# Vision tower kernel: the first image is fetched behind all eight weight pieces, and ScalarE's opening work is reordered

## Chip, cores and metric

One core of one Trainium2 chip. The metric is the device time of one execution in microseconds (us), lower is better.

## The reference, cut to what matters

```
h = tokenizer(x)            # 64 images of 3x224x224: the image and four copies shifted by
                            # one pixel, patches of 16x16 (14x14 = 196 of them, 3840 terms),
                            # layer norm over the terms, times W (3840 x 192), plus b
h = concat(cls_tok, h)      # 197 tokens of 192
h = h + attention(layernorm(h))   # 12 heads of 16, rotary embedding, softmax
h = h + experts(layernorm(h))     # 8 experts of width 768, top 1, a capacity per expert
```

All arrays are f32. The layer norm of the tokenizer has a gain gamma per term, and W is multiplied by it; the mean and the variance over the 3840 terms are taken per patch.

## The kernel before, in words

**Data.** A pixel that occurs in several of the five shifted copies is fetched once. The distinct pixels of a patch lie on KP = 121 partitions and in KT = 8 columns k. An image is a tile `xb` of 121 rows, each 8 x 196 f32 (6,272 bytes, 741 KB in all). For W the kernel forms, per partition and column, the sum over the up to five places of a pixel of gamma times the row of W: the product with the first place by ScalarE (`first_shift(k)`, L481 to L484), and four folds on top by VectorE (L911 to L918), over 97 partitions. The raw weights `wr` come in eight pieces, one per column k, of 96 partitions and 360 KB; what lies on the other partitions is fetched ahead of them.

**Precision.** Products run in f16 with a high and a low half: a high half is a rounded copy made by ScalarE, a low half is what is left, made by VectorE or GpSimd. This holds for the pixels (`xs`) and for the weights (`wfs`).

**The stages of the opening.** Nothing of a loop runs until these are through, for image 0 and the weights:
- SyncE (`sp`) issues all loads in program order on one queue: the gains (L266, L267), constants (L268, L269), the rest of the weights (L271, L272), weight pieces 0 to 3 (L275), image 0 (L278), weight pieces 4 to 7, the tokenizer's bias `brow0` on all partitions (L281, 96 KB), and then the attention weights `wstage` (L285 to L289). It then waits for the semaphore `mem` (L290), which GpSimd raises when its memsets are done (L324 to L339), and issues the remaining loads, with the one of image 1 last (L307).
- ScalarE (`act`), L503 to L514: first products of pieces 0 to 3; the high half of image 0 (L508); first products of pieces 4 to 7; the squares of image 0 (L511); then the high halves of the weights, in two halves of four columns (L491, each behind its centring).
- VectorE (`dve`): the folds of all pieces (L917); the low half of the first four pixel columns (L920); with the sum over the partitions, which TensorE makes (L647), the centring of the weights in two halves (L925); the low halves of the weights (L931); the bias (L935).
- GpSimd (`pool`): the memsets; the low half of the last four pixel columns (L349, behind the high half); three sums over the squares (L357, L359, L361).
- TensorE (`pe`): the bias sums of each piece (L641), and of each folded piece the sum over partitions (L647); then in step -1 the embedding of image 0, four groups of 12 matmuls (L712), of which the first wants the low halves `low0` and `xs_lo0` and the second `low1` and `xs_lo1`; then the column of the squares (L720). The matmuls of the attention weights (L661, L662) stand behind it.

**The steps.** `run_images` lets each engine run `step(s)` for s = -1 to 67; step s embeds image s + 1 and carries four other images through the later stages, in an order written out by hand at the end of each engine's `step`. What stands between step -1 and step 0 is the preparation of the attention weights. When the last image is through, the expert stage begins. All waits are semaphores written by hand; `PREP` lists the counts of the preparation in the order in which VectorE counts them up.

The code that the change and the steps touch:

Of the kernel before, what the change touches and what calls it, by code (L numbers as in the profile page):

```python
# [14 lines left out]
ALU, ACT, AX = mybir.AluOpType, mybir.ActivationFunctionType, mybir.AxisListType  # L15

P = 128
IMAGES, SIDE, PATCH, CH = 64, 14, 16, 3
PATCHES = SIDE * SIDE
# [4 lines left out]
FULL, EVEN = 97, 96  # L24
KP, KT, SHIFTS = 121, 8, 5
# [28 lines left out]
def after(*steps):  # L54

    done, total = {}, 0
    for s in steps:
        name, n = s if isinstance(s, tuple) else (s, 1)
        total += n
        done[name] = total  # L60
    return done
# [8 lines left out]
PREP = after("wz", "ones", "near", "std1", "idh", "trih", "code", "mult", *[(f"fold{k}", SHIFTS - 1) for k in range(KT)], "centre0", "centre1", "low0", "low1",  # L70
             "brow", "ps7", ("wcent", 4), ("wot", 2), "wst1", "wst3", "wst3b", ("wfold", 2))
# [3 lines left out]
def starts(s):  # L75

    return isinstance(s, int) and s < 0
# [20 lines left out]
def build(nc, xt, wraw, graw, braw, tokb, cls, wqkv, bqkv, wout, bout, wsw, bsw, w1, b1, w2, b2, consts, consts3, out):  # L98
    ctx = ExitStack()
    with ctx:  # L100
        sb = lambda name, shape, dt=F32: area.enter_context(nc.sbuf_tensor(name, shape, dt))
        area = ctx
        S = Sems(nc, ctx)
# [12 lines left out]
        xb = sb("xb", [KP, 2, KT, GT])  # L116
        xsq = sb("xsq", [KP, KT, GT])
# [4 lines left out]
        ones = sb("ones", [P, P])  # L122
        wfs = sb("wfs", [KP, 2, KT, D + 1], F16)
        xs = sb("xs", [KP, 2, KT, GT], F16)
        brow = sb("brow", [P, D])
        brow0 = sb("brow0", [P, D])
        xst = sb("xst", [P, 2, 4, 2])
# [137 lines left out]
        def _(sp):  # L265
# [8 lines left out]
            def embedding(k):  # L274
                sp.dma_start(wr[0:EVEN, k, :, :], wraw[0:EVEN, k, :, :]).then_inc(S[f"w_in{k}"], 16)  # L275
            for k in range(KT // 2):
                embedding(k)
            sp.dma_start(xb[:, 0, :, 0:PATCHES], xt[0:1, :, :, :].rearrange("g p k t -> (g p) k t")).then_inc(S["x_in0"], 16)  # L278
            for k in range(KT // 2, KT):
                embedding(k)  # L280
            sp.dma_start(brow0[:, :], tokb.partition_broadcast(P)).then_inc(S["tb_in"], 16)  # L281

            sp.wait_ge(S["prep"], PREP["wz"])
            for at, c, n, w, b in ((0, 0, 2 * D, wqkv, bqkv), (W_V, 2 * D, D, wqkv, bqkv), (W_SW, 0, EXPERTS, wsw, None)):
# [190 lines left out]

        @block.scalar
        def _(act):
            act.wait_ge(S["g_in"], 32)
            act.wait_ge(S["w_rest"], 32)

            def first_shift(k):  # L481

                act.wait_ge(S[f"w_in{k}"], 16)
                act.activation(wf[:, k, 0:D], wr[:, k, 0, :], ACT.Copy, scale=gb[:, 0, k, 0:1]).then_inc(S["first"], 1)  # L484

            def embedding_high():

                for k in range(2):
                    at = slice(KT // 2 * k, KT // 2 * (k + 1))
                    act.wait_ge(S["prep"], PREP[f"centre{k}"])  # L490
                    act.activation(wfs[:, 0, at, :], wf[:, at, :], ACT.Copy, scale=SCALE).then_inc(S["wfs_hi"], 1)  # L491
# [9 lines left out]
            def step(s, p, half):  # L501
                (a, b, m, c, d), (on_a, on_b, on_m, on_c, on_d) = images_of(s)
                if starts(s):  # L503
                    for k in range(KT // 2):
                        first_shift(k)
                    act.wait_ge(S["zero"], 3)
                    act.wait_ge(S["x_in0"], 16)
                    act.activation(xs[:, 0, :, 0:PATCHES], xb[:, 0, :, 0:PATCHES], ACT.Copy).then_inc(S["xs_hi"], 1)  # L508
                    for k in range(KT // 2, KT):
                        first_shift(k)  # L510
                    act.activation(xsq[:, :, 0:PATCHES], xb[:, 0, :, 0:PATCHES], ACT.Square).then_inc(S["sq"], 1)  # L511
                    act.wait_ge(S["mem"], 1)
                    embedding_high()
                    return  # L514

                def pixels_high():
# [109 lines left out]
                context_turned()  # L626
                maxima_high()
            run_images(act, step, weights_high)

        @block.tensor  # L630
# [268 lines left out]
        def _(dve):  # L899
# [11 lines left out]
            for k in range(KT):  # L911
                dve.wait_ge(S[f"w_in{k}"], 16)
                dve.wait_ge(S["first"], k + 1)
                for n in range(1, SHIFTS):
                    if n > 1:
                        dve.wait_ge(S["prep"], PREP[f"fold{k}"] - SHIFTS + n)
                    dve.scalar_tensor_tensor(out=wf[0:FULL, k, 0:D], in0=wr[0:FULL, k, n, :], scalar=gb[0:FULL, 0, k, n:n + 1], in1=wf[0:FULL, k, 0:D],  # L917
                                             op0=ALU.mult, op1=ALU.add).then_inc(S["prep"], 1)  # L918
            dve.wait_ge(S["xs_hi"], 1)
            dve.tensor_tensor(xs[:, 1, 0:KT // 2, 0:PATCHES], xb[:, 0, 0:KT // 2, 0:PATCHES], xs[:, 0, 0:KT // 2, 0:PATCHES], ALU.subtract).then_inc(S["xs_lo0"], 1)  # L920
            dve.wait_ge(S["prep_ps"], PREP_PS["gs"])
            dve.wait_ge(S["prep"], PREP[f"fold{KT - 1}"])
            for k in range(2):
                at = slice(KT // 2 * k, KT // 2 * (k + 1))
                dve.scalar_tensor_tensor(out=wf[:, at, 0:D], in0=ps[0:KP, 7, 0:D].unsqueeze(1).broadcast_to([KP, KT // 2, D]),  # L925
                                         scalar=cst[0:KP, C_CENTRE:C_CENTRE + 1], in1=wf[:, at, 0:D], op0=ALU.mult, op1=ALU.add).then_inc(S["prep"], 1)
            for k in range(2):
                at = slice(KT // 2 * k, KT // 2 * (k + 1))
                dve.wait_ge(S["wfs_hi"], k + 1)
                dve.wait_ge(S["prep"], PREP[f"centre{k}"])  # L930
                dve.scalar_tensor_tensor(out=wfs[:, 1, at, :], in0=wf[:, at, :], scalar=SCALE, in1=wfs[:, 0, at, :],  # L931
                                         op0=ALU.mult, op1=ALU.subtract).then_inc(S["prep"], 1)
            dve.wait_ge(S["prep_ps"], PREP_PS["bw"])
            dve.wait_ge(S["tb_in"], 16)
            dve.tensor_tensor(brow[:, :], ps[:, 4, 0:D], brow0[:, :], ALU.add).then_inc(S["prep"], 1)  # L935
            dve.memset(ps[:, 7, :], 0.0).then_inc(S["prep"], 1)
            dve.wait_ge(S["prep"], PREP["ps7"])
# [787 lines left out]
```

## Time and profile before

| | |
|---|---|
| time, median of 3 runs | 1884.48 us (1883.96 to 1885.46) |
| the profiled execution, its own time | 1885.9 us |
| span of the profiled execution | 1884.1 us |
| mean granted TensorE clock | 0.943 |
| busy: TensorE, VectorE, GpSimd, ScalarE | 88%, 77%, 72%, 68% of the span |
| start of the first embedding matmul (L712) | 36.28 us |
| data moved by DMA | 118.78 MB |

The span runs from the first to the last instruction; the time of the execution also holds what lies around them. The engines are PE (TensorE, with PEld for its weight loads), DVE (VectorE), ACT (ScalarE), POOL (GpSimd) and SP (SyncE; SPq is its queue of DMA issues). A row of a timeline gives the start, the length, the instruction with its line, output and inputs, and, where the engine was idle ahead of it, how long and what ended this. Rows with x2 or more are runs of the same instruction merged into one, with the length from the first start to the last end.

### The profile page before, as it was taken

The page shows a single profiled execution, that of the slowest core. Times are in us where ns is not written, and L with a number is a line of the kernel's source. Part 1 is how long each engine was busy: PE and PEld are TensorE (multiplying, and loading weights), DVE is VectorE, ACT ScalarE, POOL GpSimd, SP SyncE. Part 2 cuts the span into 40 slices and gives each one's busy share as a digit, 9 for nine tenths or more (in the row PEclk, how much of TensorE's full clock was granted, in tenths as well). Part 3 has the DMA queues.
Part 4 walks back from the last instruction along what each step waited for, and adds up shares of the span by engine and source line. Part 5 has one row for each costly group of instructions (what it writes and reads, how often), then busy time and mean ns, then how long its engine had stood idle before and what let it go on. Part 6 is the DMA issues. An engine that isn't in the chain of part 4 may idle for free. (4 is left out here: it accounts for less than half of the span.)

```text
span 1884.1 us, 64783 instructions
## 1 busy us (share of the span) xinstructions
PE 1650.8 (88%) x19502; PEld 1277.5 (68%) x19503; DVE 1456.5 (77%) x4070; ACT 1281.1 (68%) x2417; POOL 1352.6 (72%) x2419
## 2 busy tenths in 40 slices
PE   6489999999999999999999999998622799999998
PEld 5357666676766767666676766765412689999997
DVE  5578888888888888888888888887358566666664
ACT  2367777777777777777777777775324567777774
POOL 5547777777777777777877777774258677777775
PEclk9689999999999999999999999998655899999999
DMA  6222222223222222222223222220074221111110
GB/s 142 55 47 54 72 59 60 69 52 76 53 63 66 57 72 52 71 58 61 68 52 76 52 67 62 58 54 21 14 177 128 53 59 54 55 54 51 53 56 21
DMA packets 132746, 118.78 MB, mean 63 GB/s; under 512 B 11600, under 2 KB 126143, under 8 KB 132683
## 3 DMA queue, kind: packets, MB, share of 16 engines
q1 hardware_dynamic: 121067, 98.38, 21.8%
q0 software_dynamic: 11616, 19.61, 3.0%
q8 instruction: 34, 0.56, 0.1%
q14 instruction: 29, 0.24, 0.0%
HBM read 86.81 MB, written 35.59 MB: 65 GB/s over the span
## 5 line engine op out<-in xcount | busy, mean ns | idle before, releaser
L1038 DVE TENSOR_REDUCE mx<-ps 128x4 f32<-128x788 f32 x384 | 374.9, 976 | 32.1 <-PE ps L820 19.1
L554 ACT ACTIVATE pt<-ps 128x788 f32<-128x788 f32 x384 | 317.9, 828 | 86.7 <-PE ps L740 86.5
L712 PE MATMUL ps<-wfs,xs 121*128 121x193 f16 x3072 | 307.5, 251 | 2.0 <-issue 1.9
L712 PEld LDWEIGHTS ps<-wfs,xs 121*128 121x128 f16 x3072 | 253.5, 99 | 33.9 <-issue 32.7
L1580 DVE TENSOR_TENSOR hl<-hf,hh 128x512 f16<-128x512 f32 x171 | 119.1, 696 | 147.6 <-ACT hh L1375 147.6
L1455 PE MATMUL ps<-xt,w1s 128*128 128x256 f16 x1710 | 198.7, 275 | 2.2 <-issue 2.2
L1346 POOL DMA_INDIRECT out_dram<-orow,xr x114 | 150.3, 1318 | 65.2 <-issue 51.6
L686 PE MATMUL ps<-wst,t 128*128 128x384 f16 (+1 forms) x1280 | 193.8, 290 | 3.4 <-DVE rb L1045 3.4
L755 PE MATMUL ps<-pt,va 128*32 128x197 f32 (+1 forms) x3072 | 170.2, 339 | 19.2 <-ACT pt L554 18.8
L740 PE MATMUL ps<-q2t,kms 64*128 64x197 f16 x1536 | 133.4, 250 | 56.5 <-ACT pt L554 53.9
L1455 PEld LDWEIGHTS ps<-xt,w1s 128*128 x1710 | 164.8, 98 | 24.1 <-issue 3.6
L1471 PE MATMUL ps<-w2s,hh 128*128 x1368 | 180.5, 246 | 0.0
L1370 ACT ACTIVATE hf<-ps 128x512 f32<-128x512 f32 x171 | 100.4, 587 | 108.5 <-PE ps L1455 108.5
L693 PE MATMUL ps<-idh,qks 128*128 128x128 f16 (+1 forms) x2304 | 165.9, 210 | 3.4 <-POOL qks L428 2.9
L1471 PE MATMUL ps<-w2s,hl 128*128 x684 | 168.3, 246 | 0.0
L457 POOL DMA_INDIRECT records<-rec,idx x128 | 133.0, 1039 | 35.1 <-issue 31.9
L693 PEld LDWEIGHTS ps<-idh,qks 128*128 128x128 f16 (+1 forms) x2304 | 121.6, 99 | 49.6 <-issue 27.0
L820 PE MATMUL ps<-kms,qt 64*128 64x197 f16 x1536 | 133.6, 252 | 10.8 <-DVE mx L1038 9.0
L428 POOL TENSOR_TENSOR qks<-qk,qks 128x192 f16<-128x192 f32 x256 | 135.4, 550 | 7.5 <-ACT qks L584 7.5
L740 PEld LDWEIGHTS ps<-q2t,kms 64*128 64x128 f16 x1536 | 48.3, 94 | 134.5 <-issue 76.4
L1471 PEld LDWEIGHTS ps<-w2s,hh 128*128 128x128 f16 x1368 | 126.3, 97 | 9.1 <-issue 0.2
L584 ACT ACTIVATE qks<-qk 128x384 f16<-128x384 f32 x128 | 66.4, 519 | 93.4 <-DVE qk L1055 93.4
(249 smaller groups left out, 4158.6 us busy)
## 6 DMA issues: line engine op xcount, KB each, us to landing
xb<-in_xt_dram SPq DMA_DIRECT2D x64, 741.1 KB
xr<-records SPq DMA_DIRECT2D x57, 196.0 KB, 2.5
hp<-hx SPq DMA_DIRECT2D x64, 96.0 KB
hr<-hp SPq DMA_DIRECT2D x64, 96.0 KB
f<-in_L_ffn_w_dram SPq DMA_DIRECT2D x8, 576.0 KB
hp<-hx SPq DMA_DIRECT2D x64, 51.0 KB
hr<-hp SPq DMA_DIRECT2D x64, 51.0 KB
f<-in_L_ffn_w_dram SPq DMA_DIRECT2D x8, 384.0 KB
```

What stands on the lines that cost most here:

```text
L428: pool.tensor_tensor(qks[:, 1 - p, t, HEADS * w:HEADS * (w + 1), 1 + w, :], src[:, w, :, :], hi[:, w, :, :], ALU.subtract).then_inc(S["qk_ ...
L554: act.activation(pt[:, :, 2 * u:2 * u + 2, :].rearrange("p k c n -> p c k n"), ps[:, 2:4, 0:2 * TOK].rearrange("p c (k n) -> p c k n", k=2 ...
L686: last = pe.matmul(o, t1[:, q, a, t * P:(t + 1) * P], wst[:, w, c:c + n], start=(i == 0), stop=(i == 4))
L693: last = pe.transpose(half[:, i, t * P:t * P + n], qks[0:n, q, t, h:h + 2, :, :].rearrange("p h s r -> p (h s r)"), idh[0:n, 0:n])
L712: last = pe.matmul(ps[:, 6, t * 256:t * 256 + D + 1], xs[:, a, k, t * P:(t + 1) * P], wfs[:, w, k, :], start=(k == 0 and j == 0), stop=(k ...
L740: last = pe.matmul(ps[:, 2 + i, kt * TOK:(kt + 1) * TOK], kms[r, 1 - p, u, kt * P:(kt + 1) * P], q2t[r, u, 0:TOK], start=True, stop=True)
L755: last = pe.matmul(ps[32 * i:32 * i + 32, 5, 0:TOK], va[0:n, 1 - p, kt, 4 * g + i, :], pt[0:n, kt, 4 * g + i, :], start=(kt == 0), stop=(k ...
L820: last = pe.matmul(ps[:, i, q * TOK:(q + 1) * TOK], qt[r, u, q * P:(q + 1) * P], kms[r, p, u, 0:TOK], start=True, stop=True)
L1038: dve.tensor_reduce(mx[:, :, 2 * u:2 * u + 2].rearrange("p q i -> p i q"), ps[:, 0:2, 0:2 * TOK].rearrange("p i (q n) -> p i q n", q=2), A ...
L1346: pool.indirect_dma_start(out, bass.IndirectOffsetOnAxis(ap=xr[:, o, t, REC - 1:REC].bitcast(U32), axis=0), orow[:, p, t, :], None, bounds ...
L1455: last = pe.matmul(ps[:, 1 + 3 * p + f // 2, (f % 2) * PT:(f % 2 + 1) * PT], w1s[:, bass.ds(e, 1), w * FF + f * P:w * FF + (f + 1) * P], x ...
L1471: last = pe.matmul(y, a[:, 1 - p, at:at + P], w2s[:, bass.ds(e, 1), (2 * f + w) * D:(2 * f + w + 1) * D], start=False, stop=(f == FT - 1 a ...
```

## The change

The image of the first step is fetched after all eight weight pieces and after the bias, in two pieces of 9 and of 112 rows; the piece of 9 rows shares the semaphore of the bias. ScalarE runs one small activation on two columns as soon as the ones are set, makes all eight first products, then the high half of the pixels, then the high halves of the weights and only then the squares. VectorE makes the low half of its four pixel columns behind the low halves of the weights, no longer ahead of the centring. EVEN is 96 and KP is 121.

```diff
@@ SyncE @@
             for k in range(KT // 2):
                 embedding(k)
-            sp.dma_start(xb[:, 0, :, 0:PATCHES], xt[0:1, :, :, :].rearrange("g p k t -> (g p) k t")).then_inc(S["x_in0"], 16)
+            sp.dma_start(brow0[:, :], tokb.partition_broadcast(P)).then_inc(S["tb_in"], 16)
             for k in range(KT // 2, KT):
                 embedding(k)
-            sp.dma_start(brow0[:, :], tokb.partition_broadcast(P)).then_inc(S["tb_in"], 16)
+            for at, name in ((slice(EVEN + 16, KP), "tb_in"), (slice(0, EVEN + 16), "x_in0")):
+                sp.dma_start(xb[at, 0, :, 0:PATCHES], xt[0:1, at, :, :].rearrange("g p k t -> (g p) k t")).then_inc(S[name], 16)
@@ ScalarE @@
         def _(act):
+            act.wait_ge(S["prep"], PREP["ones"])
+            act.activation(xst[:, 0, 0, :], ones[:, 0:2], ACT.Copy)
             act.wait_ge(S["g_in"], 32)
             act.wait_ge(S["w_rest"], 32)
...
                 if starts(s):
-                    for k in range(KT // 2):
+                    for k in range(KT):
                         first_shift(k)
                     act.wait_ge(S["zero"], 3)
+                    act.wait_ge(S["tb_in"], 32)
                     act.wait_ge(S["x_in0"], 16)
                     act.activation(xs[:, 0, :, 0:PATCHES], xb[:, 0, :, 0:PATCHES], ACT.Copy).then_inc(S["xs_hi"], 1)
-                    for k in range(KT // 2, KT):
-                        first_shift(k)
-                    act.activation(xsq[:, :, 0:PATCHES], xb[:, 0, :, 0:PATCHES], ACT.Square).then_inc(S["sq"], 1)
                     act.wait_ge(S["mem"], 1)
                     embedding_high()
+                    act.activation(xsq[:, :, 0:PATCHES], xb[:, 0, :, 0:PATCHES], ACT.Square).then_inc(S["sq"], 1)
                     return
@@ VectorE @@
-            dve.wait_ge(S["xs_hi"], 1)
-            dve.tensor_tensor(xs[:, 1, 0:KT // 2, 0:PATCHES], xb[:, 0, 0:KT // 2, 0:PATCHES], xs[:, 0, 0:KT // 2, 0:PATCHES], ALU.subtract).then_inc(S["xs_lo0"], 1)
             dve.wait_ge(S["prep_ps"], PREP_PS["gs"])
             dve.wait_ge(S["prep"], PREP[f"fold{KT - 1}"])
...
                 dve.scalar_tensor_tensor(out=wfs[:, 1, at, :], in0=wf[:, at, :], scalar=SCALE, in1=wfs[:, 0, at, :],
                                          op0=ALU.mult, op1=ALU.subtract).then_inc(S["prep"], 1)
+            dve.wait_ge(S["xs_hi"], 1)
+            dve.tensor_tensor(xs[:, 1, 0:KT // 2, 0:PATCHES], xb[:, 0, 0:KT // 2, 0:PATCHES], xs[:, 0, 0:KT // 2, 0:PATCHES], ALU.subtract).then_inc(S["xs_lo0"], 1)
             dve.wait_ge(S["prep_ps"], PREP_PS["bw"])
-            dve.wait_ge(S["tb_in"], 16)
+            dve.wait_ge(S["tb_in"], 32)
             dve.tensor_tensor(brow[:, :], ps[:, 4, 0:D], brow0[:, :], ALU.add).then_inc(S["prep"], 1)
```

## Rows read from the trace of the kernel before

**Rows 1.** The page: busy us by engine; TensorE's granted clock in 40 slices, in tenths
```profile
PE 1650.8 (88%) x19502; PEld 1277.5 (68%) x19503; DVE 1456.5 (77%) x4070; ACT 1281.1 (68%) x2417; POOL 1352.6 (72%) x2419
...
PEclk9689999999999999999999999998655899999999
```

**Rows 2.** Windows: us, PE, PEld, DVE, ACT, POOL busy, PEclk, DMA share, GB/s
```profile
12.00:20.00 8.00, 7.33 (x37) 7.04 (x36) 5.10 (x13) 1.35 (x3) 7.94 (x12) 1.00 1.07 202
...
48.00:50.50 2.50, 0.00 (x0) 0.00 (x0) 2.24 (x6) 2.50 (x2) 0.00 (x0) 0.65 0.76 180
...
300.00:1200.00 900.00, 847.15 (x10813) 616.19 (x10812) 787.04 (x2312) 688.80 (x1340) 695.63 (x1251) 1.00 0.25 62
```

**Rows 3.** Timeline of ScalarE: start us, us, what, [idle before <-releaser]
```profile
8.67 1.28 ACT L484 ACT_TABLE_LOAD   x1 [8.67 <-DMA wr<-in_wr_dram]
...
12.86 0.46 ACT L484 ACTIVATE wf<-wr,gb 121x192 f32<-121x192 f32 x1 [0.70 <-DMA wr<-in_wr_dram]
19.27 1.51 ACT L508 ACTIVATE xs<-xb 121x1568 f16<-121x1568 f32 x1 [5.96 <-DMA xb<-in_xt_dram]
...
25.51 0.46 ACT L484 ACTIVATE wf<-wr,gb 121x192 f32<-121x192 f32 x1 [1.27 <-DMA wr<-in_wr_dram]
25.87 1.50 ACT L511 ACTIVATE xsq<-xb 121x1568 f32<-121x1568 f32 x1
34.38 1.71 ACT L491 ACTIVATE wfs<-wf 121x772 f16<-121x772 f32 x2 [7.01 <-DVE wf L925]
```

**Rows 4.** Timeline of VectorE
```profile
10.55 6.86 DVE L917 SCALAR_TENSOR_TENSOR wf<-wr,gb,wf 97x192 f32<-97x192 f32 x16 [5.87 <-ACT wf L484]
21.45 10.72 DVE L917 SCALAR_TENSOR_TENSOR wf<-wr,gb,wf 97x192 f32<-97x192 f32 x16 [4.03 <-ACT wf L484]
32.09 0.97 DVE L920 TENSOR_TENSOR xs<-xb,xs 121x784 f16<-121x784 f32 x1
33.27 1.94 DVE L925 SCALAR_TENSOR_TENSOR wf<-ps,cst,wf 121x768 f32<-121x768 f32 x2 [0.21 <-PE ps L647]
35.26 1.84 DVE L931 SCALAR_TENSOR_TENSOR wfs<-wf,wfs 121x772 f16<-121x772 f32 x2
```

**Rows 5.** Timeline of TensorE
```profile
32.22 1.01 PE L647 MATMUL ps<-wf,ones 121*128 121x192 f32 x2 [2.08 <-DVE wf L917]
...
36.28 5.26 PE L712 MATMUL ps<-wfs,xs 121*128 121x193 f16 x48
...
59.40 5.62 PE L712 MATMUL ps<-wfs,xs 121*128 121x193 f16 x48 [0.96 <-issue]
```

**Rows 6.** Timeline of GpSimd
```profile
21.24 1.66 POOL L349 TENSOR_TENSOR xs<-xb,xs 121x784 f16<-121x784 f32 x1 [0.30 <-POOL tokn L337]
27.45 1.83 POOL L357 TENSOR_TENSOR xsq<-xsq 121x784 f32<-121x784 f32 x1 [4.54 <-ACT xsq L511]
```

**Rows 7.** Timeline of VectorE beside GpSimd's operations on two tensors
```profile
27.45 2.04 DVE L917 SCALAR_TENSOR_TENSOR wf<-wr,gb,wf 97x192 f32<-97x192 f32 x1
...
70.28 0.55 DVE L1055 TENSOR_TENSOR qk<-ra,rb 128x384 f32<-128x384 f32 x1
70.75 3.74 DVE L1138 SCALAR_TENSOR_TENSOR s<-hx,rstd,s 128x192 f16<-128x192 f32 x2
...
316.03 0.55 DVE L1044 TENSOR_TENSOR ra<-ps,cst 128x384 f32<-128x384 f32 x1
```

**Rows 8.** Timeline of GpSimd beside two of these
```profile
70.38 1.98 POOL L349 TENSOR_TENSOR xs<-xb,xs 121x784 f16<-121x784 f32 x1
...
315.39 1.85 POOL L357 TENSOR_TENSOR xsq<-xsq 121x784 f32<-121x784 f32 x1
```

**Rows 9.** Timeline of SyncE: the last issues ahead of its wait, and after it
```profile
17.42 2.17 SPq L287 DMA_DIRECT2D wstage<-in_L_ffn_switch_w_dram  x2
21.04 0.23 SPq L293 DMA_DIRECT2D hx<-in_cls_tok_dram  x1
```

**Rows 10.** Windows, columns as in rows 2: the first part of image 1's embedding
```profile
59.40:62.50 3.10, 3.10 (x21) 2.90 (x22) 0.00 (x0) 1.30 (x1) 0.00 (x0) 0.52 0.00 0
```

## The prediction, made before the changed kernel was built or run

> **What bounds the kernel now.** I read the page first: TensorE is busy for 88% of the span, and its clock is low in the first slices [rows 1]. The windows then show where: from 300 to 1200 us TensorE is busy for 847 of 900 us, at a full clock [rows 2]. The change touches nothing in there, so the question is one of the opening alone: the embedding of image 0 begins at 36.28 us, and how much earlier or later it begins is what all 64 images, and the experts behind them, inherit. Then I read the opening engine by engine.
>
> ScalarE [rows 3]: the first weight piece has landed at 8.67 us, a table load of 1.28 follows, the fourth piece starts at 12.86, the image's pixels at 19.27, the last piece at 25.51. So the image stands in the middle of the weights and costs them 6.4 us (19.27 - 12.86), where three pieces before it took 1.40 each ((12.86 - 8.67) / 3) and the four behind it 1.56 each ((25.51 - 19.27) / 4). VectorE [rows 4]: sixteen folds take 6.86 us (0.43 each), then it is idle for 4.03, and the other sixteen take 10.72. Behind them stand the pixels' low half (0.97), the centring (1.94) and the weights' low halves (1.84), which let TensorE begin at 36.28 [rows 5].
>
> Why are the last folds slow? GpSimd's subtraction of pixels and its sums of squares run there [rows 6]. A fold that stands beside the 1.83 us sum takes 2.04 us instead of 0.43. At 70.75 two operations on tensors in SBUF take 3.74 together; there GpSimd had asked at 70.38 (1.98 us instead of 1.66, as it waited), while VectorE worked from 70.28 to 70.83, and got its turn ahead of the VectorE operation that followed without a gap. One with a PSUM operand, at 316.03, keeps its 0.55 beside a GpSimd operation of 1.85 [rows 7, 8]. So the two engines hold each other up where VectorE reads two SBUF tensors, and who asked first goes first.
>
> **The change, part by part.**
> - Table load ahead: a 2-column activation on ScalarE at some 1.6 us takes the load of 1.28 out of the path at 8.67; ScalarE is idle until then [rows 3], so its own cost is nothing, and without that idleness it would be 1.28 plus a small operation. VectorE's first fold moves from 10.55 to 9.28.
> - Weights in one stretch: 32 folds of 0.43 are 13.7 us, so they end at 23.0 if no piece is late. The last piece lands at 12.86 + 4 x 1.40 = 18.5 to 12.86 + 4 x 1.56 = 19.1, and is wanted at 21.3, so none is. No GpSimd work on two tensors can begin before the image is there. The sum over partitions on TensorE takes 0.5 to 1.01, the first centring half 1.0: ready at 24.7, the second at 25.6.
> - Image behind the weights: brow0 and the image, 837 KB (857 kB), follow at 19.1. The rate of 12 to 20 us, with both kinds of transfer, is 202 GB/s; an image fetched alone at 48 us gets 180 [rows 2]: 4.2 to 4.8 us. Taken is 202, as the new pieces lie more evenly: X = 19.1 + 4.2 = 23.3 for the start of the rounding. Lower bound: 18.5 + 857 kB at the 263 GB/s which the first weight pieces imply (360 KB in 1.40) = 18.5 + 3.3 = 21.8. Upper bound: today weights and image together are there at 25.51; brow0 behind them adds 0.5 at the outside, so 26.0.
> - Three edits to the queue of SyncE: brow0 is moved ahead of four pieces, which costs them 0.5 us of data in nobody's way; the image past four pieces; and one more issue of about 1 us. SyncE ends its weight issues at 19.6 and waits until 21.04 for GpSimd's memsets [rows 9], which hides it; without that cover all later loads would start 1 us later, and the first use of one of them is behind the first embedding.
> - ScalarE's new order: rounding X to X + 1.51 (23.3 to 24.8), the weights' high halves 1.71 (to 26.5), squares 1.50 (to 28.0). Moving the squares back costs nothing at first: the first of their three sums takes 1.83 on GpSimd, the others have half and a quarter of its elements, and all are wanted only at the end of the embedding.
> - GpSimd subtracts its half of the pixels from 24.9 to 26.55. VectorE's first low half is ready to run at 25.6 and is held; a held operation ends about 0.2 before its own length behind GpSimd's end (27.45 + 1.83 = 29.28, the fold at 29.49 of length 0.43), so at 27.3. The second ends at 28.2.
> - The pixels' low half now stands last on VectorE. The squares end at 28.0, so GpSimd asks for its first sum while the second low half still runs, and by the case at 70.38 it goes first: 28.2 to 30.0. The pixels' low half ends at 30.0 + 0.75 = 30.8, and TensorE begins there. That is 5.5 us before 36.28.
> - The clock. TensorE has nothing to do from about 25.5 to 30.8, where now it works on sums from 32.22 up to the embedding. The embedding takes 5.26 now; that of image 1, started after a pause, ran at a mean grant of 0.52 up to 62.5 and took 5.62 [rows 5, 10]. All at 1.2 GHz it would take 48 x 0.15 = 7.1 (21 matmuls in 3.1 us). So the new one costs between 0.3 below (its clock comes back sooner after the start) and 1.8 over the present; taken 1.0, as it starts without the bias work ahead of it.
> - Behind it (variance, hx, the weights of the attention) the order is unchanged, and its loads lie behind by more than 5 us, so the rest moves by 5.5 - 1.0 = 4.5 us.
>
> The profiled execution has 1885.9 us (span 1884.1 and 1.8 around it), 1.4 above the median of 1884.48. The sum gives 1881.4 for it and **1880.0** against the median.
>
> A rule beside the row on the image's rate: it is 0.76 of the DMA engines that work while the 121 rows are fetched alone [rows 2]. The Trainium skill (DMA: Bandwidth & Descriptors, Why a DMA increments its semaphore by 16 and not by 1) says that a copy runs on the largest number up to 16 that divides its outer size: 11 for 121 rows, 16 for 112, 9 for 9. The row lies above 11/16 = 0.69, so it does not quite agree; by the rule, an estimate, the image's 6.4 us would be 4.4 and X 0.7 later than mine, the gain 3.8.
>
> **The rivals.**
> 1. Image early. If X is below 23.1, GpSimd asks only after VectorE's last operation has begun, for the high halves can't start before the centring at 24.7. Then low halves end by 27.5 to 27.9 and the pixels' low half at 28.4 to 28.8: a gain of 7.5 to 7.9, less 1.0 for the clock: 1878.0. For it: the pace of 1.40; against it: the 202 GB/s from 12 us on.
> 2. X as forecast, but VectorE keeps its turn. The embedding starts at X + 6.1 = 29.4: 6.9 - 1.0, 1878.6. Against it stands the case at 70.38. The Trainium skill (GPSIMD Engine Reference, Specifications) speaks of contention with VectorE instructions that have two SBUF inputs; by that rule both low halves and the pixels are open to it, and the centring is not, as in the rows.
> 3. The gain is lost again: the clock comes back late and again in the next low stretches of the first images (PEclk is 6 in the second slice of 47 us and 8 in the third) [rows 1], or X lies near 25: 30.8 + 1.7 = 32.5, less 1.8 and another 1 to 2: 1882.5 to 1884.5.
> 4. Slower: the fetch of 9 rows runs on one DMA engine. An image alone moves at 180 / 12 = 15 GB/s per engine [rows 2], so 9 rows of 6.3 kB are 3.8 us on it, ahead of its share of the other rows. From the upper bound, 26.0 + 3.6 = 29.6, the embedding starts at 37.1, 0.8 later than now, and 1.8 of clock: 1887.1. It decides from X = 27.8 on. Against it: the 6.3 kB rows are nine separate pieces, and 121 rows do spread.
>
> That the image still lands at 19.27 is no case: the weights behind it now land behind it, so the queue is served in order [rows 3].
>
> **How the numbers follow.** The forecast has 0.42, rival 1 0.30, rival 2 0.06, rival 3 0.17, rival 4 0.05. The forecast's own spread (X 23.1 to 24.5, clock -0.3 to 1.8) is 1.4 to 6 us of gain. Leaving out the tails of rivals 1, 3 and 4 gives 1877.0 to 1884.0. A measurement tells 0.2%, 3.8 us, from no change. The forecast lies above it by little, so six in ten of it count as faster: 0.25 + 0.29 + 0.06 = 0.60. Same: 0.17 of it, 0.16 of rival 3 and remainders, 0.35; slower: 0.05.
>
> **What would show it.** In the changed profile: the table load at about 2 us and the first fold at 9.3; 32 folds at 0.43 without a pause, ended at 23.0; the rounding at 23.3; the first low half at some 1.7 us instead of 0.96; the pixels' low half at about 2.5 instead of 0.97, beside the first sum of squares; the first embedding at 30.8 with a length of 5.6 to 7.1. The forecast is wrong if the pixels' low half isn't held, if X lies outside 22 to 26, if folds are late for a piece, or if the embedding's start doesn't carry to image 1 and on.

## The result, and the profile after

The changed kernel takes 1881.74 us (median of 13 runs, 1879.21 to 1883.58); the kernel before, on the same chip, 1885.90 (13 runs, 1883.96 to 1888.31). The ratio is 0.9975 with a 95% interval of 0.9968 to 0.9983, that is 4.7 us less, between 3.2 and 6.0. The forecast was 1880.0, which is 4.5 us less than the 1884.48 of the three runs known then; its range, 1877.0 to 1884.0, holds the time. The profiled execution has a span of 1881.8 us and took 1883.58 as a whole, the slowest of the 13. So it shows only 2.3 us less than the profiled execution of before (1885.9), not 4.7.

ScalarE in the changed kernel, timeline of the opening:

```profile
0.71 1.28 ACT L480 ACT_TABLE_LOAD   x1 [0.71 <-PEq L1652]
2.01 0.20 ACT L480 ACTIVATE xst<-ones 128x2 f32<-128x2 f32 x1
9.82 0.46 ACT L487 ACTIVATE wf<-wr,gb 121x192 f32<-121x192 f32 x1 [7.61 <-DMA wr<-in_wr_dram]
...
14.18 0.46 ACT L487 ACTIVATE wf<-wr,gb 121x192 f32<-121x192 f32 x1 [0.84 <-DMA wr<-in_wr_dram]
16.25 0.45 ACT L487 ACTIVATE wf<-wr,gb 121x192 f32<-121x192 f32 x1 [1.62 <-DMA wr<-in_wr_dram]
...
20.42 0.45 ACT L487 ACTIVATE wf<-wr,gb 121x192 f32<-121x192 f32 x1 [0.97 <-DMA wr<-in_wr_dram]
24.15 1.51 ACT L512 ACTIVATE xs<-xb 121x1568 f16<-121x1568 f32 x1 [3.27 <-DMA xb<-in_xt_dram]
28.11 1.71 ACT L494 ACTIVATE wfs<-wf 121x772 f16<-121x772 f32 x2 [2.46 <-DVE wf L925]
29.73 1.49 ACT L515 ACTIVATE xsq<-xb 121x1568 f32<-121x1568 f32 x1
```

The table load is out of the way, the eight pieces come without a hole, and the image follows at 24.15. But the first piece lands at 9.82, where it landed at 8.67 before [rows 3]. That is not the change: a second profile of the kernel before has it at 9.92, and the nine of the edited kernels below have it between 8.78 and 9.58. So I count from the first landing below, "L + ...", where L is the time of that landing in the profile in question. The image's rounding to its high half starts at L + 14.3 (forecast: 23.3 - 8.67 = 14.6).

VectorE, timeline:

```profile
10.42 13.63 DVE L919 SCALAR_TENSOR_TENSOR wf<-wr,gb,wf 97x192 f32<-97x192 f32 x32 [5.05 <-ACT wf L487]
27.00 1.94 DVE L925 SCALAR_TENSOR_TENSOR wf<-ps,cst,wf 121x768 f32<-121x768 f32 x2 [2.95 <-PE ps L649]
28.99 1.83 DVE L931 SCALAR_TENSOR_TENSOR wfs<-wf,wfs 121x772 f16<-121x772 f32 x2
30.75 0.97 DVE L934 TENSOR_TENSOR xs<-xb,xs 121x784 f16<-121x784 f32 x1
```

All 32 folds take 13.63 us, as forecast (13.7); in [rows 4] the second sixteen alone took 10.72. Then VectorE waits 2.95 us, for TensorE's sum over the partitions. Why is it late? TensorE, timeline (the trace shows each f32 matmul as two records, so x10 is the five bias sums of one piece and x20 those of two):

```profile
9.84 6.37 PE L643 MATMUL ps<-wr,gb 121*128 121x192 f32 x20 [9.84 <-DMA wr<-in_wr_dram]
...
24.19 1.79 PE L643 MATMUL ps<-wr,gb 121*128 121x192 f32 x10
25.82 1.14 PE L649 MATMUL ps<-wf,ones 121*128 121x192 f32 x6
26.80 1.79 PE L643 MATMUL ps<-wr,gb 121*128 121x192 f32 x10
31.86 5.84 PE L714 MATMUL ps<-wfs,xs 121*128 121x193 f16 x48 [3.27 <-DVE xs L934]
```

The last fold is done at 24.05, but the bias sums of piece 6 stand ahead in TensorE's program and end at 25.8; then three folded pieces are summed in one go (x6). TensorE has no hole from the first landing on: it needs 6.37 us for the bias sums of the first two pieces and then 1.95 us for the bias sums of a piece and a folded sum, where VectorE needs 1.70 (13.63 / 8).

GpSimd, timeline:

```profile
25.74 1.67 POOL L350 TENSOR_TENSOR xs<-xb,xs 121x784 f16<-121x784 f32 x1 [4.71 <-ACT xs L512]
31.30 2.11 POOL L358 TENSOR_TENSOR xsq<-xsq 121x784 f32<-121x784 f32 x1 [3.89 <-ACT xsq L515]
33.49 1.01 POOL L360 TENSOR_TENSOR xsq<-xsq 121x392 f32<-121x392 f32 x1
34.58 0.60 POOL L362 TENSOR_TENSOR xss<-xsq 121x196 f32<-121x196 f32 x1
```

Its subtraction is over at 27.4, before the first low half can start at 28.99, so nothing is held there; and this time the pixels' low half (30.75) is ahead of the first sum of squares, which is the one that waits (2.11 instead of 1.83 in [rows 6]). The embedding starts at 31.86, L + 22.0; before it was L + 27.6 (36.28 - 8.67), and L + 27.2 in the second profile of that kernel. The windows show the granted clock in the last column but two:

```profile
28.60:31.80 3.20, 0.00 (x0) 0.00 (x0) 3.15 (x5) 2.61 (x3) 0.50 (x1) 1.00 0.77 156
32.00:34.00 2.00, 2.00 (x19) 1.92 (x18) 0.48 (x1) 0.00 (x0) 1.92 (x2) 0.69 0.36 76
34.00:36.00 2.00, 2.00 (x14) 1.87 (x13) 0.00 (x0) 0.00 (x0) 1.10 (x2) 0.50 0.00 0
36.00:38.00 2.00, 2.00 (x24) 1.98 (x22) 0.00 (x0) 0.00 (x0) 0.00 (x0) 0.96 0.00 0
```

TensorE was idle for 3.27 us, then its clock went to 1.2 GHz (0.50 in the column) about a microsecond after the embedding had begun. The embedding took 5.84 us, where 4.20 is possible (below). How the gain carries is seen in when the finished patches of an image are written (start of the write of hx):

```profile
39.59 0.74 DVE L1020 SCALAR_TENSOR_TENSOR hx<-ps,xst,brow 128x192 f32<-128x192 f32 x2 [0.84 <-POOL xst L367]
...
63.69 0.74 DVE L1020 SCALAR_TENSOR_TENSOR hx<-ps,xst,brow 128x192 f32<-128x192 f32 x2 [0.81 <-POOL xst L367]
...
1277.98 0.74 DVE L1020 SCALAR_TENSOR_TENSOR hx<-ps,xst,brow 128x192 f32<-128x192 f32 x2 [0.32 <-POOL xst L367]
```

The profile of before has 43.44, 66.79 and 1280.04 there: a lead of 3.85 us at image 0, 3.10 at image 1 and 2.06 at image 63. Between images 0 and 1 it shrinks by what the embedding of image 1 takes longer, 6.34 us here against 5.62 in [rows 5], in both with a stretch at the low clock. But the second profile of the kernel before (b0 below) has 43.19, 67.53 and 1281.90, and 6.62 for that embedding. Against it the lead is 3.60, 3.84 and 3.92, and doesn't shrink. Two profiles of one and the same kernel differ by 1.86 us at image 63, so one pair of profiles can't tell how much of the lead is lost on the way.

### The profile page after: what moved, and what is told of

Read it like the earlier page. It is cut to its first block and busy times, and to the rows that moved or that the text cites. A ratio compares the mean times of both kernels' runs of the same rounds, so it can differ in the third digit from the quotient of the medians.

```text
span 1881.8 us, 64785 instructions
## 1 busy us (share of the span) xinstructions
PE 1648.0 (88%) x19502; PEld 1275.7 (68%) x19503; DVE 1454.7 (77%) x4070; ACT 1282.1 (68%) x2418; POOL 1354.1 (72%) x2419
## 5 line engine op out<-in xcount | busy, mean ns | idle before, releaser
L757 PE MATMUL ps<-pt,va 128*32 128x197 f32 (+1 forms) x3072 | 170.2, 339 | 19.4 <-ACT pt L556 19.3
```

The lines of the kernel that those rows point to most:

```text
L757: last = pe.matmul(ps[32 * i:32 * i + 32, 5, 0:TOK], va[0:n, 1 - p, kt, 4 * g + i, :], pt[0:n, kt, 4 * g + i, :], start=(kt == 0), stop=(k ...
```

## The experiments

Ten kernels ran. All but the first are edits of the changed kernel. **Theory A:** the engines' own queues set the start now: TensorE's bias sums delay the centring. **Theory B:** landings and folds set it. **Theory C**, in e5's expectation, is on how the gain divides. **Theory D:** GpSimd and VectorE hold each other up where VectorE reads two SBUF tensors, who asked first goes first. What the two hold in turn is called the port below.

| | bias sums of the first two pieces | centring starts at L + | from there to the embedding | embedding starts at L + | embedding takes | median us | ratio to before (95%) |
|---|---|---|---|---|---|---|---|
| before, two profiles | 6.39, 6.67 | 24.6, 24.2 | 3.01, 3.01 | 27.6, 27.2 | 5.26, 4.21 | 1885.90 | 1 |
| the change | 6.37 | 17.2 | 4.86 | 22.0 | 5.84 | 1881.74 | 0.9975 (0.9968 to 0.9983) |
| e1, bias sums behind | 6.74 | 16.0 | 4.86 | 20.9 | 4.20 | 1882.26 | 0.9974 (0.9965 to 0.9983) |
| e2, no early table load | 6.35 | 17.2 | 4.85 | 22.0 | 5.84 | 1881.96 | 0.9975 (0.9966 to 0.9984) |
| e3, pixels' low half ahead | 6.60 | 17.4 | 3.01 | 20.4 | 4.21 | 1878.49 | 0.9961 (0.9947 to 0.9975) |
| e5, image in the middle | 5.42 | 19.1 | 4.86 | 24.0 | 5.84 | 1884.68 | 0.9990 (0.9981 to 0.9999) |
| e6, squares ahead | 5.70 | 16.5 | 6.83 | 23.3 | 6.62 | 1884.09 | 0.9989 (0.9980 to 0.9999) |
| e7, TensorE kept at work | 6.42 | 17.2 | 4.85 | 22.1 | 4.20 | 1879.39 | 0.9964 (0.9950 to 0.9977) |
| e8, low half between | 5.66 | 14.9 | 4.35 | 19.3 | 4.21 | 1878.08 | 0.9961 (0.9947 to 0.9974) |
| e9, image in one piece | 6.02 | 16.8 | 4.88 | 21.7 | 5.84 | 1882.13 | 0.9982 (0.9973 to 0.9991) |
| e10, e8 and idle matmuls | 5.71 | 14.9 | 4.44 | 19.35 | 4.21 | 1877.54 | 0.9958 (0.9945 to 0.9972) |

(L is the first activation on weights on ScalarE, less the table load of 1.28 where that stands between. The first five columns are of the one profiled execution of each kernel. Medians come from four sessions, in which the kernel before had 1885.9 to 1886.6; the ratios are within a session.)

The first column varies by 1.3 us, with the same five matmuls per piece each time, and the centring follows it. In the six kernels with the change's order on TensorE and all folds done in time (the change, e2, e3, e6, e7, e9), the centring starts 10.8 us behind the end of that first stretch, within 0.02. This is the strongest evidence that TensorE's own queue sets the centring. It also means that starts of two profiles differ by up to a microsecond without any edit; what an edit on VectorE does is read from the column behind the centring.

**b0, the kernel before once more.** No edit.

> The kernel before once more, for a second profile of it. If the first weight piece's landing is a property of the queue's order, it lands at 8.7 us again and the kernel with the change has it at 9.8; if it differs from run to run, this one may have it anywhere from 8.5 to 10. The first embedding should start at 36.3 (35.8 to 37.4, by the landing), and its length lie between 4.6 and 6.0, by the clock.

The landing was at 9.92, the embedding started at 37.08 and took 4.21 us, and the run took 1886.42. So the landing differs from run to run by more than a microsecond, and so does the first embedding's length (5.26 and 4.21).

**e1, bias sums of piece 6 behind the folded sums.**

```diff
-            for k in range(KT - 1):
+            for k in range(KT - 2):
                 bias(k)
                 if k > 0:
                     folded(k - 1)
+            folded(KT - 3)
             folded(KT - 2)
             folded(KT - 1).then_inc(S["prep_ps"], 1)
+            bias(KT - 2)
             bias(KT - 1).then_inc(S["prep_ps"], 1)
```

> The kernel with the change, with the bias sums of piece 6 moved behind the folded sums on TensorE. Theory A (in the changed kernel TensorE's own queue delays the centring: VectorE is idle for 2.95 us until 27.0): the centring starts at 24.7, about 0.6 after the last fold, and the start of the embedding comes 0.2 to 1.9 us earlier than 31.86: 30.0 if GpSimd's first sum of squares does not get ahead of the pixels' low half, 31.6 if it does, since the squares then end at 28.9 and the second low half at 29.05. Theory B (the landings or the folds set the centring): it still starts near 27 and nothing moves.

Timelines of TensorE and VectorE in e1:

```profile
23.35 1.47 PE L649 MATMUL ps<-wf,ones 121*128 121x192 f32 x8
24.65 3.42 PE L643 MATMUL ps<-wr,gb 121*128 121x192 f32 x20
29.71 4.20 PE L716 MATMUL ps<-wfs,xs 121*128 121x193 f16 x48 [1.64 <-DVE xs L936]
```
```profile
9.43 13.63 DVE L921 SCALAR_TENSOR_TENSOR wf<-wr,gb,wf 97x192 f32<-97x192 f32 x32 [4.07 <-ACT wf L487]
24.85 1.94 DVE L927 SCALAR_TENSOR_TENSOR wf<-ps,cst,wf 121x768 f32<-121x768 f32 x2 [1.79 <-PE ps L649]
```

The landing was a microsecond earlier here, so the absolute times of the expectation shift with it. The centring starts 1.8 us behind the last fold instead of 2.95, the embedding 1.2 us earlier (L + 20.9): theory A holds. The expected 0.6 was not reached. The bias sums of piece 5 still stand ahead, and TensorE had been slower over its first two pieces than in the change (6.74 against 6.37). Counted from the end of these, the centring comes after 9.3 us instead of 10.8: the order is worth 1.5 us, and in e8, with the same order on TensorE but 5.66 for the first two pieces, the centring stands 0.69 behind the last fold. The median did not follow: 0.9974 is no better than the change. The runs spread from 1877.85 to 1884.05; the profiled one kept its clock through the embedding, with 1.64 us of idleness ahead of it. Whether the long ones lost it was not seen, so why the median stayed is open.

**e2, without the early table load.**

```diff
-            act.wait_ge(S["prep"], PREP["ones"])
-            act.activation(xst[:, 0, 0, :], ones[:, 0:2], ACT.Copy)
```

> The kernel with the change without the early activation, so that the table load of 1.28 us stands behind the first landing again. Theory A: folds end about 1.3 us later (25.3 instead of 24.05) and the centring starts at 27.0 all the same, as TensorE's bias sums of piece 6 end only at 25.8: the embedding starts at 31.9, 0.0 to 0.3 later, time ratio to before 0.9975 as with the change. Theory B: centring and embedding are 1.3 us later (33.1).

The folds end at 24.7 (L + 15.5; with the change at L + 14.2), the centring starts at 26.37, L + 17.2 as with the change, and the time ratio is the same 0.9975. The early table load is worth nothing in this change: its 1.3 us go into the wait for TensorE. This decides against theory B for the change; in e5 and e8, where the centring stands 0.69 behind the last fold, the folds do set it.

**e3, pixels' low half ahead of the centring**, as before the change:

```diff
+            dve.wait_ge(S["xs_hi"], 1)
+            dve.tensor_tensor(xs[:, 1, 0:KT // 2, 0:PATCHES], ...).then_inc(S["xs_lo0"], 1)
             dve.wait_ge(S["prep_ps"], PREP_PS["gs"])
...
-            dve.wait_ge(S["xs_hi"], 1)
-            dve.tensor_tensor(xs[:, 1, 0:KT // 2, 0:PATCHES], ...).then_inc(S["xs_lo0"], 1)
```

> The kernel with the change, with the low half of the first four pixel columns ahead of the centring on VectorE, as in the kernel before. VectorE is idle there from 24.05 to 27.0. If VectorE gets the port first when the pixels' high half is done at 25.7, the low half costs nothing and the embedding starts 0.9 us earlier (30.9). If GpSimd gets it first, the low half is held to 28.1 and the centring with it: the embedding starts at 32.0 to 32.3, 0.2 to 0.4 later.

Timelines of VectorE and GpSimd in e3:

```profile
24.63 0.97 DVE L922 TENSOR_TENSOR xs<-xb,xs 121x784 f16<-121x784 f32 x1 [1.54 <-ACT xs L512]
```
```profile
24.68 2.46 POOL L350 TENSOR_TENSOR xs<-xb,xs 121x784 f16<-121x784 f32 x1 [3.70 <-ACT xs L512]
```

VectorE got the port first and GpSimd's subtraction waited (2.46 instead of 1.67), and the embedding started 1.6 us earlier, not 0.9. From the centring to the embedding it is 1.85 us less (3.01 against 4.86). I had counted only the low half's own 0.97; where the change put it, the second low half of the weights (0.9) stands ahead of it too, which the first group of matmuls doesn't need. The time falls to 1878.49. That is the start, and the clock too: TensorE is idle for 1.42 us only, and its embedding takes 4.21.

**e5, the image in the middle of the weights again**, in its two pieces.

```diff
             for k in range(KT // 2):
                 embedding(k)
-            sp.dma_start(brow0[:, :], tokb.partition_broadcast(P)).then_inc(S["tb_in"], 16)
-            for k in range(KT // 2, KT):
-                embedding(k)
             for at, name in ((slice(EVEN + 16, KP), "tb_in"), (slice(0, EVEN + 16), "x_in0")):
...
+            for k in range(KT // 2, KT):
+                embedding(k)
+            sp.dma_start(brow0[:, :], tokb.partition_broadcast(P)).then_inc(S["tb_in"], 16)
```

> The kernel with the change, with image 0 (still in its two pieces) fetched between the weight pieces again; all else as changed. Measured from the first landing of weights (ScalarE's first wait for it), the first embedding starts 22.0 us later with the change and 27.2 to 27.6 before it. If the gain is that of the order on the DMA queue, this one is back at 27. Theory C (most of the gain is that no work of GpSimd on two tensors runs beside the folds any more, and only the rest is the order of the loads): all 32 folds take 0.43, the last piece lands 16.8 after the first, the last fold ends 2.2 behind that, and the embedding starts at 24.2 to 24.8, so that about 2.7 of the 5.1 to 5.6 us come from the engines' order and 2.5 from the loads' order. Time ratio to before 0.9985.

The embedding starts at L + 24.0. So of some 5.4 us the order on the engines and the split of the image bring about 3.4, and the image's place in the queue about 2.0, each within the microsecond by which TensorE's first stretch moves the change's own start. The split alone is not priced here. Two parts of the expectation missed: the last piece lands at L + 14.0, not 16.8, as there are 5.3 us between the fourth and fifth product instead of 8.0 (12.86 to 20.89 before), with the image in two pieces instead of one; and GpSimd's subtraction falls into the folds and holds one (timeline of VectorE):

```profile
25.05 1.71 DVE L919 SCALAR_TENSOR_TENSOR wf<-wr,gb,wf 97x192 f32<-97x192 f32 x1
```

The ratio of 0.9990 is 1.9 us, less than the 3.4. TensorE is idle for 3.27 us here too, and e7 prices that; that this is the whole difference is not shown.

**e6, squares ahead of the weights' high halves on ScalarE.**

```diff
+                    act.activation(xsq[:, :, 0:PATCHES], xb[:, 0, :, 0:PATCHES], ACT.Square).then_inc(S["sq"], 1)
                     act.wait_ge(S["mem"], 1)
                     embedding_high()
-                    act.activation(xsq[:, :, 0:PATCHES], xb[:, 0, :, 0:PATCHES], ACT.Square).then_inc(S["sq"], 1)
```

> The kernel with the change, with the squares ahead of the weights' high halves on ScalarE. ScalarE is idle there for 2.5 us, so by its own queue this costs nothing, and a theory that looks at ScalarE alone says: the embedding starts at 22.0 from the first landing, as changed. Theory D (GpSimd's sums over two tensors hold up VectorE's operations on two SBUF tensors, one after the other, who asked first goes first): the sums run from 27.4, each of them holds one low half, and the embedding starts 1.2 us later, at 23.2 to 23.4, with the low halves and the pixels' low half at 1.0, 1.7 and 1.3 us instead of 0.96 each.

Timelines of VectorE and GpSimd in e6:

```profile
27.43 3.41 DVE L931 SCALAR_TENSOR_TENSOR wfs<-wf,wfs 121x772 f16<-121x772 f32 x2
30.75 1.36 DVE L934 TENSOR_TENSOR xs<-xb,xs 121x784 f16<-121x784 f32 x1
```
```profile
26.48 1.85 POOL L358 TENSOR_TENSOR xsq<-xsq 121x784 f32<-121x784 f32 x1
28.40 1.61 POOL L360 TENSOR_TENSOR xsq<-xsq 121x392 f32<-121x392 f32 x1
30.09 1.20 POOL L362 TENSOR_TENSOR xss<-xsq 121x196 f32<-121x196 f32 x1
```

ScalarE had room, and yet the embedding starts 1.3 us later: each sum of GpSimd holds one operation of VectorE, and each of those delays the next sum (1.61 and 1.20 instead of 1.01 and 0.60). The two low halves take 3.41 instead of 1.83, where 2.7 was expected, and the pixels' low half 1.36. So the price on VectorE is 2.0 us (6.83 against 4.86 behind the centring). That the start moved by 1.3 only, as expected, is luck: the centring was 0.7 us earlier in this profile, as TensorE took 5.70 for its first two pieces. Theory D holds, in turns. The Trainium skill (GPSIMD Engine Reference, Specifications) has VectorE instructions with two SBUF inputs contend with GpSimd; the trace agrees.

TensorE was idle for 5.24 us ahead of the embedding, which took 6.62, so the ratio of 0.9989 holds both losses.

**e7, TensorE kept at work.** The 8 matmuls (x16 in the trace) read data already there and write a bank that nothing reads at that time; they are work on top.

```diff
             bias(KT - 1).then_inc(S["prep_ps"], 1)
+            for n in range(8):
+                pe.matmul(ps[:, 5, 0:D], gb[0:FULL, 1, 0, n % 5:n % 5 + 1].broadcast_to([FULL, P]), wr[0:FULL, 0, n % 5, :], start=True, stop=True)
```

> The kernel with the change, with 8 matmuls more on TensorE behind the last bias sums (2.7 us, into a bank nobody reads then). They fill most of the 3.27 us for which TensorE is idle ahead of the first embedding. If that idleness is what puts TensorE to 1.2 GHz at 32.8, the clock stays at 2.4 GHz, the first embedding takes 4.2 us instead of 5.84, and the time falls by 1 to 2 us in the median (1879.7 to 1880.7 against 1881.7, ratio to before 0.9968). If the clock has its own course, the embedding takes 5.8 again and the time stays.

Timeline of TensorE, then windows, in e7:

```profile
27.46 2.76 PE L658 MATMUL ps<-wr,gb 97*128 97x192 f32 x16
30.89 4.20 PE L716 MATMUL ps<-wfs,xs 121*128 121x193 f16 x48 [0.67 <-DVE xs L936]
```
```profile
31.00:33.00 2.00, 2.00 (x26) 2.00 (x25) 0.50 (x2) 0.00 (x0) 1.92 (x2) 1.00 0.64 126
33.00:35.00 2.00, 2.00 (x27) 2.00 (x25) 0.00 (x0) 0.00 (x0) 1.14 (x2) 1.00 0.00 0
```

The clock stays at 2.4 GHz, the embedding takes 4.20 instead of 5.84 at the same start, and the ratio falls from 0.9975 to 0.9964. That is some 2 us, but the intervals of the two overlap; what is shown is the 1.64 us of the embedding.

**e8, low half between centring and the weights' low halves, with e1's order on TensorE.**

```diff
+            dve.wait_ge(S["xs_hi"], 1)
+            dve.tensor_tensor(xs[:, 1, 0:KT // 2, 0:PATCHES], ...).then_inc(S["xs_lo0"], 1)
             for k in range(2):
                 at = slice(KT // 2 * k, KT // 2 * (k + 1))
                 dve.wait_ge(S["wfs_hi"], k + 1)
...
-            dve.wait_ge(S["xs_hi"], 1)
-            dve.tensor_tensor(xs[:, 1, 0:KT // 2, 0:PATCHES], ...).then_inc(S["xs_lo0"], 1)
```

> The kernel with the change, with the bias sums of piece 6 behind the folded sums (as in e1) and the low half of the first four pixel columns between the centring and the low halves of the weights. From e1's rows: centring 24.85 to 26.8, pixels' low half to 27.7, first low half to 28.6: the embedding starts at 19.8 from the first landing (22.0 with the change, 20.9 in e1, 20.4 in e3), with TensorE idle for 0.6 us only and its clock at 2.4 GHz, so that the embedding takes 4.2 us, and the squares' sums may be awaited for up to 0.8 us. Time 1877.5 to 1879, ratio to before 0.9955 to 0.9962. If the pixels' low half is held up by GpSimd's subtraction instead, the start is at 20.5.

The start is L + 19.3, better than the 19.8 expected, but not for VectorE's sake: the pixels' low half is held a little by GpSimd's subtraction (1.57 instead of 0.97), and centring to embedding takes 4.35 where 3.8 was expected. The centring came at L + 14.9 instead of 16.0, since TensorE's first two pieces took 5.66 us and not e1's 6.74. Windows of e1 and of e8, in this order, with the same program on TensorE:

```profile
13.00:15.00 2.00, 2.00 (x8) 2.00 (x7) 1.86 (x6) 0.50 (x2) 2.00 (x2) 1.00 1.02 261
```
```profile
13.00:15.00 2.00, 2.00 (x12) 2.00 (x12) 1.90 (x6) 0.46 (x1) 2.00 (x2) 1.00 1.07 260
```

TensorE is busy all the time in both, but gets through 8 matmul records in e1 and 12 in e8, though the granted clock reads 1.00 in both. What sets this is open. Median 1878.08.

**e9, the image in one piece of 121 rows behind the weights.** The waits for the second piece go with it.

```diff
-            for at, name in ((slice(EVEN + 16, KP), "tb_in"), (slice(0, EVEN + 16), "x_in0")):
-                sp.dma_start(xb[at, 0, :, 0:PATCHES], xt[0:1, at, :, :].rearrange("g p k t -> (g p) k t")).then_inc(S[name], 16)
+            sp.dma_start(xb[:, 0, :, 0:PATCHES], xt[0:1, :, :, :].rearrange("g p k t -> (g p) k t")).then_inc(S["x_in0"], 16)
```

> The kernel with the change, with image 0 in one piece of 121 rows again, behind the weights. With the change, its rounding starts 13.9 to 14.4 us after the first landing of weights. By the number of engines that divides 121 (11, against 16 for 112 rows) it starts 1.0 to 1.8 us later, at 15.2 to 16.0; if the engines share the load evenly in any case, it stays at 14.2. In both cases theory A says that the first embedding doesn't move (22.0 from the first landing), since the centring, which TensorE's bias sums hold until 17.2, is what the low halves wait for; the time is that of the changed kernel, 1881.7, within 1 us.

Timeline of ScalarE in e9:

```profile
9.03 0.45 ACT L486 ACTIVATE wf<-wr,gb 121x192 f32<-121x192 f32 x1 [6.82 <-DMA wr<-in_wr_dram]
...
24.76 1.51 ACT L510 ACTIVATE xs<-xb 121x1568 f16<-121x1568 f32 x1 [4.79 <-DMA xb<-in_xt_dram]
```

The rounding starts at L + 15.7 instead of some 14.2, 1.5 us later, and the embedding at L + 21.7 all the same. While the image is on its way, the DMA engines are less busy and move less in e9. Windows of the change and of e9, in this order, the last two columns being the DMA share and GB/s:

```profile
20.50:23.50 3.00, 3.00 (x20) 3.00 (x19) 2.83 (x8) 0.38 (x1) 0.54 (x3) 1.00 1.10 226
```
```profile
20.50:23.50 3.00, 3.00 (x20) 3.00 (x19) 2.59 (x7) 0.00 (x0) 0.66 (x3) 1.00 0.78 151
```

By the rule of the Trainium skill (DMA: Bandwidth & Descriptors, Why a DMA increments its semaphore by 16 and not by 1) 121 rows run on 11 engines and 112 on 16. The delay agrees with the 1.0 to 1.8 us that this gave; the share of 0.78 lies above 11/16 = 0.69, as it did in the prediction's row. Split and early table load are both reserve in this change: they make something earlier that then waits for TensorE.

**e10, e8 with 3 matmuls more behind the bias sums.**

```diff
             bias(KT - 1).then_inc(S["prep_ps"], 1)
+            for n in range(3):
+                pe.matmul(ps[:, 5, 0:D], gb[0:FULL, 1, 0, n:n + 1].broadcast_to([FULL, P]), wr[0:FULL, 0, n, :], start=True, stop=True)
```

> e8 with 3 matmuls more on TensorE behind the last bias sums, which shorten its idleness ahead of the first embedding from 1.1 to 0.1 us. The embedding starts at 19.3 from the first landing as in e8 and takes 4.2 us. If e8 still loses its clock in some executions, the median falls by 0.3 to 1 us (1877.0 to 1877.8) and the spread narrows; if its clock holds with 1.1 us of idleness, the median stays at 1878.1 and the ratio to before at 0.9961.

The median is 1877.54 (1876.08 to 1879.74), ratio 0.9958; against e8 the difference is within the intervals, and the spread is no narrower (3.7 us against 3.4). It has the lowest ratio of all, 7.9 us below the kernel before (0.0042 x 1886.56), but e3, e7 and e8 are not clearly apart from it.

## Why the prediction came out as it did

- **Table load ahead, folds.** The 32 folds took 13.63 us against 13.7 and none was late for a piece. That the start would move to 9.28 held only from the landing: 10.42 is L + 0.6, as forecast (9.28 - 8.67).
- **First centring half ready at 24.7, 1.7 us behind the last fold.** This step failed. It has the centring start at 23.7, which is L + 15.0, with 0.5 to 1.01 us between for TensorE's sum. It started at 27.00, L + 17.2, 2.95 us behind the last fold. I took TensorE to be free, but it was at work on bias sums from the first landing on, and those of piece 6 stood ahead of the folded sums in its own program. e1's order takes 1.5 of the 2.2 us away; in e8, where the first two pieces also took only 5.66 us, the centring came at L + 14.9. e2 showed that the wait swallowed the table load's gain.
- **The image at 23.3.** L + 14.3 measured, L + 14.6 forecast. The total is right, with one part misplaced: the sum has brow0 behind the weights, where the diff has it ahead of piece 4. There it is seen as 2.07 us between the fourth and fifth product (14.18 to 16.25); the last product is at L + 10.6 (forecast L + 10.4), and the image follows 3.7 us behind it (forecast 4.2, with brow0). But it didn't decide: e9 delayed it by 1.5 us without moving the embedding.
- **The first low half and the pixels' low half held.** Neither was, which the prediction itself names as a sign of being wrong. As the centring came late, GpSimd's subtraction was over, and the squares ended behind the second low half, not ahead of it. The mechanism is real (e3, e5, e6), the places were wrong. From the centring to the embedding 7.1 us were forecast (23.7 to 30.8) and 4.86 measured. These 2.2 us and the 2.2 us lost at TensorE cancel, so that the start, L + 22.0, met the forecast of L + 22.1 by luck.
- **The clock, 1.0 us over the present.** The present was no firm base: the embedding took 5.26 in the first profile of before and 4.21 in the second. In both the granted clock fell to 0.50 ahead of it, while TensorE had little more to do than wait for held folds (2.47 and 2.08 us of idleness before its sums in the first). It was back between 38 and 39 us in the first, and between 36 and 37 in the second. The 5.84 of the change is 0.6 over the first and 1.6 over the second, so the term was within its range, and too large or too small by the profile that one takes.
- **The carry.** Counted from the landing, the embedding starts 5.1 to 5.6 us earlier; the median gain is 4.7. The patches of image 63 are 2.06 us earlier than in one profile of before and 3.92 than in the other. That the lead carries is shown; how the rest divides between the clock and the spread of single executions is not.
- **The rivals.** Rival 1 wants X below 23.1, and 8.67 + 14.3 is 23.0. What it says of GpSimd then happened, its first sum asked only after VectorE's last operation had begun (31.30 and 30.75), but because the centring was late; its start of 28.4 to 28.8 (L + 19.7 to 20.1) rests on the same centring at 24.7 and was missed by 2 us. Rival 2's turn was not put to the test in the change; e6, where GpSimd's sums came between VectorE's operations, speaks against it. Of rival 3 the low clock of image 1 was there (6.34 us), but the time was below its 1882.5. Rival 4 did not happen.

**Where the gain comes from:** the folds no longer stand beside GpSimd's work on two tensors and follow each other without a hole (from 10.72 to 6.8 us for the second sixteen), and the image no longer delays the weights. The last fold ends 9.3 us earlier (L + 23.5 to L + 14.2). Of that 7.0 to 7.4 us reach the centring, as TensorE is late for it, and 5.1 to 5.6 us the embedding, as the pixels' low half now stands behind the centring (4.86 against 3.01 us from there on).

## To carry to other kernels

In an opening where several engines work on pieces as they land, follow each engine's program to the last piece: the one that needs longest for all of them (here TensorE, with 6.4 us for the first two and 1.95 for each further one, against VectorE's 1.70) ends last, and work that nobody waits for belongs behind its last urgent instruction. Reorder for who shares the port, not only for who is idle: moving the squares into ScalarE's idle time cost 2.0 us on VectorE. Look at what TensorE does just ahead of the work that was moved forward: here an idle gap cost 1.6 us of the embedding. And take a second profile of the same kernel before a difference of a microsecond is explained.

## What the hardware showed beyond that

- The first weights landed between 8.67 and 9.92 us in twelve profiles, with the same issues ahead of them.
- With 3.27 to 3.29 us of idleness ahead of it the first embedding met the low clock in the four profiles that had it (5.84 each); with 5.24 us in e6 it took 6.62; with 0.25 to 1.64 us it kept 2.4 GHz and took 4.20 or 4.21 (e1, e3, e7, e8, e10). In the kernel before no gap stood right ahead of it, but two of 2.47 and 2.08 us with short sums between; the granted clock was 0.50 from 32 us on.
- TensorE's bias sums of the first two pieces took 5.42 to 6.74 us in twelve profiles, with a granted clock of 1.00 in the record, where those of two pieces took 3.42 later (e1).
- Two engines that ask for the port at nearly the same time: in e3 VectorE, 0.05 us ahead in the trace, went first.
